# One attention stage re-ordered, and three tile-routing stages folded together, in a four-layer audio tower

## The diff under test

In the attention stage: the small job `out1` moves from step 4 to step 0 and the projections from steps 0, 2, 3 to 2, 3, 4; the sync queue issues the context's stores and load before the projections' stores; the re-shaped load has one semaphore and three transfers instead of two and six; the scores use 32 rows of the arrays instead of 17; direct and turned scores of a step are issued back to back after all the waits of both, ahead of the step's small jobs; VectorE takes the maximum ahead of the small jobs, and ScalarE copies the weighed result ahead of the exponential.

In the tile part: `ln6`, `ln6b` and the token signs are one stage that derives both normalisations from one variance; the tile weights' sums are loaded and reduced earlier, during `ln3b` and `ln4`; in the sort the tie-breaking bias and the block offset are added by TensorE, several VectorE passes go, and the one-hot is written in the other order.

```diff
-        STEP_OF = {"proj0": 0, "max1": 1, "proj1": 2, "proj2": 3, "out1": 4, "out0": 6, "max0": 7, "ctx": 8, "q0": 9,
+        STEP_OF = {"out1": 0, "max1": 1, "proj0": 2, "proj1": 3, "proj2": 4, "out0": 6, "max0": 7, "ctx": 8, "q0": 9,
                    "y": 9, "k0": 10, "q1": 11, "k1": 11}
...
+                    pool.wait_ge(flat_in, 48 * (i + 2))
                     for b in range(2):
-                        pool.wait_ge(flat_in[b], 48 * (i + 2))
...
 # sync: the block "if there(i, kind, 1)" (tok stores, flat loads) now stands behind
 #       "if there(i, kind, -2)" (store_ctx(1), wait, load ctok); its load is
-                    for b in range(2):
-                        for t in range(QT):
-                            ... ap=[[WIDE, P], [T * WIDE, 4], [1, USED]])
+                    for t in range(QT):
+                        ... ap=[[WIDE, P], [T * WIDE, HEADS], [1, USED]])
...
-            def direct(i, kind, par, s):
-            def turned(i, kind, par, s):
+            def scores(i, kind, par, s):
+                if ahead:
+                    pe.wait_ge(exp_done, STEPS * i + s - 2 - BEFORE + 1)
+                if behind:
+                    pe.wait_ge(max_done, STEPS * i + s)
+                if ahead:
+                    for e, g in enumerate(groups):
+                        at = slice(32 * g, 32 * g + 32)
+                        mm = nc.tensor.matmul(PAIR[2 * s % 3][:, e, 0:T], qT[...], kT[...])
+                    mm.then_inc(direct_done, 1)
+                if behind:
+                    for e, g in enumerate(groups2):
+                        at = slice(32 * g, 32 * g + 32)
+                        mm = nc.tensor.matmul(PAIR[(2 * s + 1) % 3][0:n, e, 0:T], kT[...], qmax[...])
+                    mm.then_inc(turned_done, 1)
...
             def row(i, kind, par):
                 for s in range(STEPS):
+                    scores(i, kind, par, s)
                     for name in at_step(s)[:1]:
                         misc(i, kind, par, name)
-                    if there(i, kind, 0):
-                        direct(i, kind, par, s)
-                    if there(i, kind, lagged(s)[2]):
-                        turned(i, kind, par, s)
...
-def route_stage(nc, chip, dram):
+def tile_norm_stage(nc, chip, src, dst, twice):
...
+                nc.scalar.activation(rstd[:, n % 2, :]..., var, ACT.Ln, bias=chip.eps[:, 0:1])
+                nc.scalar.activation(rstd2[:, n % 2, :]..., var, ACT.Ln,
+                                     bias=chip.eps_squared[:, 0:1], scale=1.0 + EPS)
+                nc.scalar.activation(rstd[:, n % 2, :], rstd[:, n % 2, :], ACT.Exp, scale=-0.5)
+                nc.scalar.activation(rstd2[:, n % 2, :], rstd2[:, n % 2, :], ACT.Exp, scale=-0.5)
...
+                nc.vector.tensor_tensor(halves(dst[:, cols]), cen[n % 3], halves(rstd[:, n % 2, :]), ALU.mult)
+                nc.vector.tensor_tensor(halves(twice[:, cols]), cen[n % 3], halves(rstd2[:, n % 2, :]), ALU.mult)
+                if n >= 1:
+                    signs(n - 1)      # the three passes of L2283, L2286, L2288, on 1024 columns
...
 # sort_stage
-            then(nc.vector.scalar_tensor_tensor(out=keyc, in0=sc[:, :, TILES:SIGS], scalar=8.0, in1=minus_tile...))
-            then(nc.vector.scalar_tensor_tensor(out=key, in0=sc[:, :, 0:TILES], scalar=64.0, in1=minus_tile...))
-            then(nc.vector.tensor_tensor(one[:, :, :], key[:, :, :], best[:, :].unsqueeze(2).broadcast_to(big),
-                                         ALU.is_equal))
+            then(nc.vector.tensor_tensor(one[:, :, :],
+                                         key[:, :, :].rearrange("p n t -> p t n"),
+                                         best[:, :].unsqueeze(1).broadcast_to(by_tile), ALU.is_equal))
...
-            then(nc.vector.tensor_tensor(cmp[:, :, :], count..., multiples..., ALU.is_gt))
-            then(nc.vector.tensor_reduce(nblk[:, :], cmp[:, :, :], AX.X, ALU.add))
+            then(nc.vector.tensor_scalar(nblk, bank, 1.0 / P, (P - 1.0) / (2 * P), ALU.mult, ALU.add))
+            then(... + ROUND), then(... - ROUND)          # 64 columns each
...
-                nc.vector.tensor_tensor(key[:, tiles, :], bank, row(offset[:, :], [P, RB, TILES]), ALU.add)
+                nc.vector.tensor_tensor(key[:, tiles, :].rearrange("p n t -> p t n"), bank,
+                                        one[:, :, tiles], ALU.mult)
-            then(nc.vector.tensor_tensor(key[:, :, :], key[:, :, :], one[:, :, :], ALU.mult))
...
 # make_tile_constants, called between the chunks of ln4
+    if 1 <= n <= 4:
+        dve.wait_ge(chip.tile_wd_in, 64)
+        nc.vector.tensor_reduce(chip.tile_sums[:, tiles], chip.tile_wd[:, tiles, :], AX.X, ALU.add)
```

More of the change, by code:

```diff
@@ L894, in row @@
                     sp.dma_start(ctok[0:LAST, QT - 1, :], source[(QT - 1) * P:T, :]).then_inc(ctx_in, 16)
+                if there(i, kind, 1):
+                    if i >= 0:
+                        sp.wait_ge(flat_in, 48 * (i + 1))
+                    for t in range(QT):
+                        sp.wait_ge(misc_kept, uses(i, kind, f"proj{t}") + 1)
+                        target = chip.flat_qkv.rearrange("(t s) c -> t (s c)", s=RPT)
+                        sp.dma_start(target[t * P:(t + 1) * P, :],
+                                     tok[:, t, :, :].rearrange("p s c -> p (s c)")).then_inc(tok_stored, 16)
+                    sp.wait_ge(tok_stored, 48 * (i + 2))
+                    if i >= 0:
+                        sp.wait_ge(qk_ready, 4 * (i + 1))
+                        sp.wait_ge(v_ready, i + 1)
+                    for t in range(QT):
+                        first = chip.flat_qkv[t * P:, :]
+                        source = bass.AP(tensor=first.tensor, offset=first.offset,
+                                         ap=[[WIDE, P], [T * WIDE, HEADS], [1, USED]])
+                        sp.dma_start(flat[:, t, :, :], source).then_inc(flat_in, 16)
                 if there(i, kind, -1):
                     sp.wait_ge(misc_kept, uses(i, kind, "out0") + 1)
-                    if kind == "mid" or i >= 2:
+                    if i >= 2:
                         sp.wait_ge(ctx_in, 32 * (i - 1))
@@ L950, in misc @@
                 mm.then_inc(misc_done, 1)
-            def direct(i, kind, par, s):
+            def scores(i, kind, par, s):
+                ahead, behind = there(i, kind, 0), there(i, kind, lagged(s)[2])
                 hp, t = divmod(s, QT)
                 b, groups = group(hp)
[L956 to L966, removed]
@@ L968, in turned @@
-            def turned(i, kind, par, s):
[L970 to L986, removed]
+                if ahead:
+                    if hp % 2 == 0 and t == 0:
+                        pe.wait_ge(misc_kept, uses(i - 1, "edge" if isinstance(i, int) and i - 1 < 2 else "mid", f"k{b}") + 1)
+                    if kind == "mid" or STEPS * i + s - 2 - BEFORE >= 0:
+                        pe.wait_ge(exp_done, STEPS * i + s - 2 - BEFORE + 1)
+                    elif s >= 3:
+                        pe.wait_ge(max_done, s - 2)
@@ new lines, in scores @@
+                hp2, t2, back = lagged(s)
+                b2, groups2 = group(hp2)
+                n = P if t2 < QT - 1 else LAST
+                if behind:
+                    if s == BEFORE:
+                        pe.wait_ge(misc_kept, uses(i, kind, "max0") + 1)
+                    if s == QT:
+                        pe.wait_ge(misc_kept, uses(i, kind, "max1") + 1)
+                    if isinstance(i, int) and i == NB:
+                        pe.wait_ge(max_done, STEPS * NB)
+                        pe.wait_ge(exp_done, STEPS * i + s - 3 - BEFORE + 1)
+                    else:
+                        pe.wait_ge(max_done, STEPS * i + s)
@@ L1106, in row @@
                 for s in range(STEPS):
-                    for name in at_step(s)[:1]:
-                        keep(i, kind, par, name)
                     if there(i, kind, 0):
                         largest(i, par, s)
-                    for name in at_step(s)[1:]:
+                    for name in at_step(s):
                         keep(i, kind, par, name)
@@ L2239 @@
 PER_BANK = CH // SIGS
-def route_stage(nc, chip, dram):
+def tile_norm_stage(nc, chip, src, dst, twice):
     with ExitStack() as ctx:
[L2249 to L2252, removed]
+        sb, sem = open_stage(nc, ctx, "ln6")
+        W = 2 * CH
+        N = NTOK // W
+        sq = sb("sq", [P, 2, W])
+        rstd = sb("rstd", [P, 2, W])
+        rstd2 = sb("rstd2", [P, 2, W])
+        pos_sig = sb("pos_sig", [P, 2, W], BF16)
         above = sb("above", [P, SIGS])
-        pos_sig = sb("pos_sig", [P, NTOK], BF16)
-        loaded = [sem("loaded0"), sem("loaded1")]
-        summed = sem("summed")
         filled = sem("filled")
+        centred = sem("centred")
+        squared = sem("squared")
+        averaged = sem("averaged")
+        logged = sem("logged")
+        logged_twice = sem("logged_twice")
+        rooted = sem("rooted")
```

(148 more changed lines are left out.)

110 lines of the change are left out of this document (46 added, 64 removed).

## What the kernel has to compute

```python
# layer 1 attention: 8 "heads" are a plain reshape of each clip's (371, 128) to (8, 371, 16)
Q = (x @ Wq.T + bq).reshape(B * H, L, 16); K = ...; V = ...
attn = softmax(einsum('bqd,bkd->bqk', Q, K) * 16 ** -0.5, axis=-1)
context = einsum('bqk,bkd->bqd', attn, V).reshape(B, L, D)
out = layernorm(context @ Wo.T + bo + x) * gamma + beta

# layer 2 feed-forward: each token goes to one of 64 tiles, chosen by signs
x  = layernorm(h)                              # outside
xf = (layernorm(x) * gamma + beta).reshape(N, D)   # inside: normalised a second time
tile_sigs = sign(Wd.mean(axis=1))              # (64, 128)
cluster_sigs = sign(tile_sigs.reshape(8, 8, D).mean(1))
best_c = argmax(sign(xf) @ cluster_sigs.T)     # then argmax over that cluster's 8 tiles
y = spline MLP of xf with the weights of the chosen tile
return x + y
```

## The kernel as it stood

| what | value |
|---|---|
| median of 3 runs | 4831.44 us (4824.76 to 4842.5) |
| the profiled execution's own time | 4824.57 us |
| its span | 4822.8 us |
| mean granted TensorE clock | 0.901 of full speed |
| busy share: PE, PEld, DVE, ACT, POOL | 84%, 52%, 55%, 46%, 28% |
| layer 1 attention, first to last VectorE maximum (L1102 x192, mean 931 ns) | 888.2 to 1425.8 us |
| VectorE idle before L1102, ended by the direct scores L964 | 268.9 us in 162 waits |
| one steady row: issues of the load `at_flat<-flat_qkv` (L885) | 1135.83 and 1168.94 us |
| `ln6` begins (first matmul L165) | 3297.33 us |
| four reductions of tile weights L2292, median | 2283 ns each |
| VectorE passes over 3072 elements in the sort, L2398, L2404, L2405, L2416, L2418 | 3.36, 3.36, 3.35, 3.36, 3.35 us |

### Its profile

One profiled execution on the slowest core, in us unless ns is written; L12 is line 12 of the kernel. 1 busy time (PEld: TensorE's weight loads), 2 busy tenths in 40 slices (PEclk: granted clock), 3 DMA queues, 4 the chain that ended last, 5 costly groups with the idle time before them and its releaser, 6 DMA issues. The chain is left out here.

```text
span 4822.8 us, 78086 instructions
## 1 busy us (share of the span) xinstructions
PE 4032.2 (84%) x23175; PEld 2486.7 (52%) x23175; DVE 2673.9 (55%) x7373; ACT 2232.7 (46%) x5399; POOL 1346.8 (28%) x1756
## 2 busy tenths in 40 slices
PE   7999995788886799969999999996268888588695
PEld 4555552333334455536666666662157777256353
DVE  0566665334434132346666666664579999365464
ACT  2556553333344233335445445444068887144342
POOL 0333330100000710512222222221255554300735
PEclk8999997678777899979999999998589999698897
DMA  2400000122211211210000000001112221100233
GB/s 108 136 0 0 0 0 0 49 47 53 51 36 20 79 45 35 68 61 1 1 1 1 1 1 1 1 1 29 34 57 59 59 59 51 44 1 1 88 86 90
DMA packets 278520, 175.53 MB, mean 36 GB/s; under 512 B 144737, under 2 KB 257554, under 8 KB 277138
## 3 DMA queue, kind: packets, MB, share of 16 engines
q1 hardware_dynamic: 253954, 122.48, 9.2%
q0 software_dynamic: 24320, 49.91, 3.6%
HBM read 113.77 MB, written 74.76 MB: 39 GB/s over the span
## 5 line engine op out<-in xcount | busy, mean ns | idle before, releaser
L2600 PE MATMUL psum<-spl_table,spl_part 128*128 128x128 f32 x3360 | 405.7, 279 | 24.6 <-DVE spl_part L2680 24.6
L2600 PEld LDWEIGHTS psum<-spl_table,spl_part 128*128 128x128 f32 x3360 | 384.7, 192 | 45.3 <-DVE spl_part L2680 42.5
L2647 ACT ACTIVATE spl_line<-spl_hn,spl_coef 128x128 f32<-128x128 f32 x896 | 366.9, 484 | 0.0
L2680 DVE SCALAR_TENSOR_TENSOR spl_part<-spl_hn,spl_line 128x128 f32<-128x128 f32 x1680 | 349.3, 284 | 11.7
L1809 PE MATMUL psum<-at_both 128*128 128x128 f32 (+2 forms) x1536 | 329.7, 358 | 0.2 <-DVE at_bent L1930 0.2
L444 POOL TENSOR_SCALAR at_probs<-at_probs,at_inverse 128x371 f32<-128x371 f32 x384 | 219.8, 592 | 393.4 <-DVE at_inverse L600 393.4
L1102 DVE TENSOR_REDUCE at_qk<-psum 128x2 f32<-128x742 f32 x192 | 178.5, 931 | 270.0 <-PE psum L964 268.9
L1953 POOL TENSOR_SCALAR at_probs<-at_probs,at_inverse 128x128 f32<-128x128 f32 (+2 forms) x384 | 194.9, 521 | 466.6 <-DVE at_inverse L1917 459.1
L1809 PEld LDWEIGHTS psum<-at_both 128*128 128x128 f32 x1536 | 246.0, 190 | 111.0 <-issue 56.1
L561 ACT ACTIVATE at_probs<-at_probs,at_negmax 128x371 f32<-128x371 f32 x384 | 228.8, 597 | 157.3 <-DVE at_negmax L589 157.3
L1846 ACT ACTIVATE at_both<-psum 128x256 f32<-128x256 f32 (+2 forms) x192 | 114.7, 598 | 402.9 <-DVE at_both L1895 402.9
(11 more groups left out here) (408 smaller groups left out, 8921.7 us busy)
## 6 DMA issues: line engine op xcount, KB each, us to landing
ex_xs<-part_x SPq DMA_DIRECT2D x240, 64.0 KB, 1.9
part_y<-ex_y SPq DMA_DIRECT2D x240, 64.0 KB, 1.5
flat_qkv<-at_tok SPq DMA_DIRECT2D x48, 256.0 KB, 2.0
at_flat<-flat_qkv SPq DMA_DIRECT2D x96, 100.0 KB, 2.4
part_x<-in_zeros SPq DMA_DIRECT2D x17, 512.0 KB, 11.2
sorted_x<-in_zeros SPq DMA_DIRECT2D x14, 512.0 KB, 24.4
spl_xs<-sorted_x SPq DMA_DIRECT2D x112, 64.0 KB, 1.7
sorted_y<-spl_y SPq DMA_DIRECT2D x112, 64.0 KB
```

What stands on the lines that cost most here:

```text
L2600: nc.tensor.matmul(Y[k % 2][:, 0:P], part[:, k % 2, g, :], table[:, k, P:2 * P], start=(at == 0), stop=False)
L2647: nc.scalar.activation(to[:, k % 2, g, :], hn[:, k % 2, :], ACT.Identity, scale=coef[:, k, g:g + 1], bias=coef[:, k, GRID + g:GRID + g + 1 ...
L2680: nc.vector.scalar_tensor_tensor(out=part[:, j, g, :], in0=hn[:, j, :], scalar=g / GRID, in1=line[:, j, g, :], op0=ALU.is_ge, op1=ALU.mult ...
```

## On the chip

The edit saved 3.3% of the run time.

| | before | after |
|---|---|---|
| median of the timed executions | 4836.97 us (4824.76 to 4846.42) | 4675.97 us (4670.57 to 4685.84) |
| ratio, 95% interval | | 0.9671 (0.964 to 0.9702) |
| the profiled execution's own time, its span | 4824.57, 4822.8 us | 4685.84, 4684.1 us |
| mean granted TensorE clock | 0.901 | 0.921 |
| layer 1 attention: first to last row maximum | 888.2 to 1425.8 us | 887.5 to 1344.9 us |

The kernel is 161 us faster by the medians. The two profiled executions differ by 139 us: that of after is the slowest of its four, and that of before is among the fastest of its kernel. In the two profiled executions the attention gives 82.3 us (1457.05 to 1374.79).

The account below looks back on a forecast made before the run. Attention and tile part each set the end while they run, so their savings add: 4831 less 70 for the attention and 66 for the tile part gives about 4695 us, range 4625 to 4765.

Parts of the forecast that it names:

- The wait for the context: Attention row: TensorE's 3.41 us stand until the context is back goes when it is asked for ten microseconds earlier.
- The low clock: Attention row: the 13 us at clock 0.51 behind the context wait go with it; some 5.5 us come back.
- The 32 rows cost nothing: Attention scores: using 32 rows of the array adds no time.
- The common wait: Attention steps: direct scores lose overlap with the previous maximum; 1.94 us a step, about 28.8 us a row instead of 24.
- 70 us for the attention: Attention, 16 rows of 33.1 us: each falls by 4.3 to about 28.8 us, 70 us less in all.
- The way to the other side: Attention: shorter bursts with pauses keep the clock at 0.5; row about 40 us, kernel about 4875 us; slower given 0.04.
- The tile part: Second norm through sort, with reductions moved into the fourth norm: net 66 us less.
- The stretch up to the first score matmul: Tile part: 60.4 us from the second norm goes; the merged norm costs some 12 us, a tail of signs 2.
- The sort: Tile part: about five VectorE passes of 3.36 us go and the one-hot shrinks, 25 us less in all.
- one-hot: Sort in the tile part: its 14.66 us should fall by about 8.
- The fourth norm, with the four reductions: Tile part: the reductions moved into this norm cost about 5 us.

## Review

### Why the prediction was right in the sum and wrong in a reason

Forecast were 4695 us, in 4625 to 4765; measured 4676. Forecast were 70 us from the attention and 66 from the tile part.

**Main cause.** The kernel gained 161 us. About 76 us are the tile part: with the old attention and the new tile part the kernel took 4755.6 us against 4831.4. About 80 us are the attention. They come from TensorE's granted clock, whose mean over the middle of the attention went from 0.79 to 0.96, and from the wait for the context of some 3.4 us in each row, which is gone. Three parts of the change make them up, and all kernels named here have the new tile part. With the old attention, but 32 rows of the array for each score, the kernel took 4720.0 us at a mean clock of 0.86. With the early request added (the context asked for at the start of the row, ahead of the projections' transfers) it took 4621.0 us at a clock of 1.00. Then the common wait (both kinds of score of a step are issued together, when the waits of both are over) takes 55 us back, to 4676.0 us. The rows and the early request need each other. The early request with 17 rows and a wait for each kind of score took 4720.9 to 4778.8 us. The whole change with 17 rows took 4818.2 us at a clock of 0.66, so without the rows of zeros the attention's change would have been a loss.

**The wait for the context: right.** I said that asking for it ten microseconds earlier removes the wait. In the trace of after, TensorE turns the context right behind the scores, without a wait.

**The low clock: the step that failed.** The prediction read, "removes that wait, and with it, I take it, the low clock". The clock does fall behind a wait of 2.08 or 3.50 us, also with 32 rows; that half of it was right. But with 17 rows it falls without any such wait: the kernel with the early request, the common wait and 17 rows kept TensorE waiting for 1.1 us at most in the middle of the attention, and had a clock of 0.66. With 32 rows and the same waits it was 0.96, with a fall in single rows only. The trace of before had a sign of this. Around 939 us, ahead of the first wait for the context, a pair of scores goes from 0.58 to 0.99 us, though TensorE had been busy for 7.09 of 7.50 us and had waited for 0.41 us at most. The prediction read one steady row only, in which the fall stands behind the wait.

**"The 32 rows cost nothing": true, and it missed the part on which the attention's gain hangs.** A pair of scores lasts 0.58 us at full clock with 17 rows and with 32. The Trainium skill, page "TensorE: Matmul & The Clock Gate", section "Why this matters for your kernels", says that one matmul of 32 rows takes the time of one of 128; no run here has a score of 128 rows, and the traces show the same for 17 and 32. But I put the whole change of rows at zero, and inside the changed kernel it was worth 142 us. How busy TensorE is does not explain it. At full clock it was busy for 15.99 of 20 us with 17 rows, and the clock fell right behind; with 32 rows it was busy for 97.53 of 120 us, the same share, and the clock held. The same page, in its section "What's actually happening", lets the gate follow how busy TensorE has been. By the busy time that the profile shows, these two stretches would be alike, and the measurement decides: here the number of rows in use moved the clock, with zeros in the added rows. Why it does so stays open.

**The common wait: right in kind, and its cost came out as forecast.** I took away the overlap between direct scores and the previous maximum and forecast steps of 1.94 us and a row of 28.8; a step took 1.93 us and a row 27.9 at full clock, 28.6 on average, since single rows lose the clock. Without the common wait I had 24 us a row; it took 25.8. Most of that miss is in the working: 59 matmuls in 13 us at half clock against 90 in 13 us at full clock give back 4.5 us, and not 5.5, and so a row of 25.2. That the change would be faster without the common wait was measured, 50 to 55 us.

**70 us for the attention: 80 measured.** The row came out within 0.2 us of the forecast. The rest is the base: 33.1 us is one steady row, and the 538 us of the old attention are 33.6 for each of its 16 clips, 8 us more in all.

**The way to the other side.** It was that pauses in every step would keep the clock low throughout the attention, a row would last about 40 us, and the kernel would end at 4875 us. With 17 rows and the pauses it nearly did: 37.0 us a row on average and 4818 us. The 32 rows kept it off. I gave the mechanism small odds without seeing which line of the change decided it, so the forecast was near the measurement partly by luck.

**The tile part: right, term by term.** The stretch up to the first score matmul lost 45.3 us (88.9 to 43.7, forecast 60.4 less 12 less 2). The sort lost 23.4 us where 25 were forecast, and its one-hot fell by 9.3 where 8 were forecast. The fourth norm, with the four reductions, grew by 3.1 us (35.7 to 38.8, from its first table load to the next stage), where 5 were forecast. Together that is 65.6 us where 66 were forecast.

### What to carry to other kernels

A matmul that leaves part of the array unused is not only unused capacity: where the TensorE clock is seen to fall in a stretch of small matmuls, try padding the contraction with zeros to full groups of rows, since it cost no time here and brought 36 us alone and at least 100 with the wait removed. Take out the long wait as well, because neither worked well without the other: the early request with 17 rows moved the kernel by -35 to +23 us against the old attention. One wait for two kinds of work is the later of the two waits for both; let each wait for itself where one could have run beneath the other, and time a change's parts one by one, as one part here cost 50 us inside a gain of 161.

### What the runs showed of the hardware that was not expected

The granted clock depended on how many rows of the array the score matmuls used, with operands of zero in the added rows: 0.96 with 32 rows, 0.66 with 17, in otherwise the same kernel. It fell from 1.00 to half behind a TensorE wait of 2.08 us and of 3.50 us with 32 rows, and with 17 rows in stretches whose longest idle was 1.1 us, once after 7.5 us in which it was 0.41 us. With 32 rows and waits of up to 1.03 us in every row it fell in single rows and held in the others; what sets these rows apart was not found. Whether it is the rows in the mask, their weights or their columns that count was not tried. The kernel with 17 rows, the early request and a wait for each kind of score also had the widest scatter of all, 4721 to 4779 us, where the same one with 32 rows stayed within 8 us. It is not the 17 rows alone that scatter: with the common wait and 17 rows, nine executions also stayed within 8 us.

The order of a strided pass on VectorE mattered as well: the same 128x3072 comparison, f32 in and bf16 out, took 14.66 us when it read in order and wrote across, and 5.35 us when it wrote in order and read across.
